# Maxima flipped by a VectorE transpose, with four transfers, a new drain order and sums copied in halves

### Which function is being tuned?

```python
x = x + 0.5 * ffn(layernorm(x))       # x is 16 x 512 x 128
x = x + attn(layernorm(x))            # 16 heads of 8
x = x + 0.5 * ffn(layernorm(x))

def ffn(x):                           # ternary weights, 128 -> 512 -> 128
    return gelu(x @ ternary(W1).T + b1) @ ternary(W2).T + b2

def attn(x):
    q, k, v = (split_heads(x @ w.T + b) for w, b in ((wq, bq), (wk, bk), (wv, bv)))
    p = softmax(q @ k.T / sqrt(16))   # over 512 keys
    return merge_heads(p @ v) @ wo.T + bo
```

### Which lines change?

- VectorE transposes a pair's stage of 128x32 itself, in blocks of 32x32, one unit after the pair's last maximum. The transpose and copy of the other two engines are gone, and with them their place in the ring. The flipped maxima lie as four pieces, and four transfers bring them to `q_rows`: two issued by SyncE, two by GpSimd.
- ScalarE copies a group's sums in two halves, and TensorE begins to turn the first half when it is there.
- The order of TensorE's work in the drain and in the tail is new, and VectorE adds the second half's residual of B before the statistics of the first half.

```diff
-TURN = 6
+FLIP = 4
...
-        m_stage = sb("m_stage", [P, 2, 2 * PARTS * T], F32R)
-        m_turned = sb("m_turned", [2 * PARTS * T, 2, P])
+        m_stage = sb("m_stage", [P, 2, BLOCK], F32R)
+        m_turned = sb("m_turned", [P, 2, BLOCK])
...
-        ring, place = [], {}
-        for k in range(UNITS + LEAD):
-            v, ago = divmod(k - TURN, UNITS_OF_PAIR)
-            largest = [("max", v)] if ago == 0 and 0 <= v < LAST_PAIR else []
-            scores = [("scores", k - LEAD, s) for s in range(2)] if k >= LEAD else []
-            ring += largest + scores if turned_at(k) is None else scores + largest
-        for n, what in enumerate(ring):
-            place[what] = n
+        ring = [(u, s) for u in range(UNITS) for s in range(2)]
+
+        def place(u, s):
+            return 2 * u + s
...
+        def wait_max(e, v):
+            e.wait_ge(m_in[v % 2], M_IN // 2 * (v // 2 + 1))
+            e.wait_ge(m_by_pool[v], M_IN // 2)
+
+        def max_transfer(e, v, n, landed):
+            g, hh = divmod(v, PAIRS)
+            to = q_rows[MAX_ROWS, g, hh, :].bitcast(F32).rearrange("r (j n i) -> r j n i", j=T, i=BLOCK)
+            e.dma_start(to[:, :, n, :], m_turned[n * BLOCK:n * BLOCK + 2 * PARTS * T, v % 2, :]).then_inc(landed, 16)
...
-                if v < LAST_PAIR:
-                    e.wait_ge(bank_used, place["max", v] + 1)
-                else:
-                    e.wait_ge(last_max_out, 1)
-                e.dma_start(q_rows[MAX_ROWS, g, hh, :].bitcast(F32).rearrange("r (j l) -> r j l", l=P),
-                            m_turned[:, v % 2, :]).then_inc(m_in[v], 16)
+                e.wait_ge(m_flipped, v + 1)
+                for n in range(2):
+                    max_transfer(e, v, n, m_in[v % 2])
...
+            def send_max(v):
+                e.wait_ge(m_flipped, v + 1)
+                for n in range(2, P // BLOCK):
+                    max_transfer(e, v, n, m_by_pool[v])
...
                 split_max(v)
                 if v == 0:
                     clear_rows(B, k_rows, slice(GROUPS - 1, GROUPS))
                     clear_rows(B, q_rows, slice(NG, NG + 1))
+                    send_max(v)
...
-            def max_out(n, v):
-
-                if v >= 2:
-                    e.wait_ge(m_in[v - 2], M_IN)
-                e.wait_ge(bank_filled, n + 1)
-                e.activation(m_turned[:, v % 2, :], ring_bank(n)[0:2 * PARTS * T, 0:P], ACT.Copy).then_inc(bank_used, 1)
...
-                e.activation(o_sb[:, :], shared[:, :], ACT.Copy).then_inc(o_out_done, 1)
-
-            for n, what in enumerate(ring):
-                if what[0] == "max":
-                    max_out(n, what[1])
-                    if what[1] == 0:
-                        parts_high(B, att[B].k_ps, k_parts, bk_c, att[B].k_hi, st_bank[1])
-                        whole_out(B, 1, st_bank[1])
-                        whole_out(B, 2, shared)
-                    continue
-                _, u, s = what
+                for cols in HALF:
+                    e.activation(o_sb[:, cols], shared[:, cols], ACT.Copy).then_inc(o_out_done, 1)
...
+            def flip_max(v):
+
+                e.wait_ge(m_low, v + 1)
+                if v >= 2:
+                    wait_max(e, v - 2)
+                e.transpose(m_turned[:, v % 2, :], m_stage[:, v % 2, :].bitcast(F32)).then_inc(m_flipped, 1)
...
+                    v, after = divmod(index - FLIP, UNITS_OF_PAIR)
+                    if v >= 0 and after == 0:
+                        flip_max(v)
...
-            e.wait_ge(last_max_turned, 1)
-            e.wait_ge(m_in[LAST_PAIR - 2], M_IN)
-            e.tensor_copy(m_turned[:, LAST_PAIR % 2, :], s_pair[0][0:2 * PARTS * T, 1, 0:P]).then_inc(last_max_out, 1)
+            flip_max(LAST_PAIR)
...
+            att_residual_piece(1, st_bank[1])
             statistics_piece(0)
-            att_residual_piece(1, st_bank[1])
...
-            def turn_max(v):
-
-                n = place["max", v]
-                ring_free(n)
-                e.wait_ge(m_low, v + 1)
-                e.transpose(ring_bank(n)[0:2 * PARTS * T, 0:P], m_stage[:, v % 2, :].bitcast(F32), ident[:, :])\
-                    .then_inc(bank_filled, 1)
...
-                e.wait_ge(o_out_done, g + 1)
                 for j in range(T):
+                    if j % (T // 2) == 0:
+                        e.wait_ge(o_out_done, 2 * g + j // (T // 2) + 1)
...
+            shifted(UNITS - 7, 0)
+            turn_attn(A, s_pair[0][:, 0, :])
             weighted(GROUPS - 2, 2)
-            e.wait_ge(s_used, len(taken))
-            e.wait_ge(m_low, LAST_PAIR + 1)
-            e.transpose(s_pair[0][0:2 * PARTS * T, 1, 0:P], m_stage[:, LAST_PAIR % 2, :].bitcast(F32), ident[:, :])\
-                .then_inc(last_max_turned, 1)
-            shifted(UNITS - 7, 0)
             shifted(UNITS - 7, 1)
             shifted(UNITS - 6, 0)
             shifted(UNITS - 6, 1)
-            turn_attn(A, s_pair[0][:, 0, :])
             shifted(UNITS - 5, 0)
+            weighted(GROUPS - 2, 3)
+            project_out(A, s_pair[0][:, 1, :])
             shifted(UNITS - 5, 1)
-            weighted(GROUPS - 2, 3)
-            e.wait_ge(last_max_out, 1)
-            project_out(A, s_pair[0][:, 1, :])
             shifted(UNITS - 4, 0)
             shifted(UNITS - 4, 1)
+            turn_o(GROUPS - 2, s_pair[0][:, 0, :])
             shifted(UNITS - 3, 0)
-            turn_o(GROUPS - 2, s_pair[0][:, 0, :])
             shifted(UNITS - 3, 1)
             shifted(UNITS - 2, 0)
             shifted(UNITS - 2, 1)
             weighted(GROUPS - 1, 0)
-            weighted(GROUPS - 1, 1)
             shifted(UNITS - 1, 0)
             shifted(UNITS - 1, 1)
+            weighted(GROUPS - 1, 1)
             turn(A, second, in_one(s_pair[0][:, 1, :]))
             weighted(GROUPS - 1, 2)
             weighted(GROUPS - 1, 3)
@@ -1121,15 +1117,15 @@
             hidden_low(A, second, range(0, 1))
             hidden_high(A, second, range(2, 3))
             turn_attn_piece(0, st_bank[2])
-            hidden_high(A, second, range(3, 4))
             hidden_low(A, second, range(1, 2))
             turn_attn_piece(1, shared)
+            hidden_high(A, second, range(3, 4))
             project_out_piece(0, st_bank[0])
-            ffn_out(A, second, in_one(st_bank[2]), (0,), range(0, 1))
             project_out_piece(1, st_bank[1])
             hidden_low(A, second, range(2, 3))
+            ffn_out(A, second, in_one(st_bank[2]), (0,), range(0, 1))
+            ffn_out(A, second, in_one(st_bank[2]), (0,), range(1, 2))
             hidden_low(A, second, range(3, 4))
-            ffn_out(A, second, in_one(st_bank[2]), (0,), range(1, 2))
             ffn_out(A, second, in_one(st_bank[2]), (0,), range(2, 3))
             turn_piece(0, shared)
             ffn_out(A, second, in_one(st_bank[2]), (0,), range(3, 4))
@@ -1137,8 +1133,8 @@
             hidden_piece(0, second[A].h_ready)
             ffn_out_piece(0, st_bank[1], range(0, 1))
             ffn_out_piece(0, st_bank[1], range(1, 2))
+            ffn_out_piece(0, st_bank[1], range(2, 3))
             hidden_piece(1, last.h_ready)
-            ffn_out_piece(0, st_bank[1], range(2, 3))
             ffn_out_piece(0, st_bank[1], range(3, 4))
             ffn_out_piece(1, st_bank[0], range(0, 1))
             ffn_out_piece(1, st_bank[0], range(1, 2))
```

More of the change, by code:

```diff
@@ L49, in build @@
     ROWS_IN = 16 * 2 * TERMS
-    M_IN = 16
+    BLOCK = 32
+    M_IN = 16 * (P // BLOCK)
     OF_GROUP = 2 * PAIRS * DH
@@ L172, in build @@
         k_first, q_first = sem("k_first"), sems("q_first", PAIRS)
-        rows_in, m_in = sems("rows_in", GROUPS), sems("m_in", GROUPS * PAIRS)
+        rows_in, m_in = sems("rows_in", GROUPS), sems("m_in", 2)
+        m_by_pool = sems("m_by_pool", GROUPS * PAIRS)
         rows_clear = sems("rows_clear", NB)
         s_ps, s_used = sem("s_ps"), sem("s_used")
-        last_max_turned, last_max_out = sem("last_max_turned"), sem("last_max_out")
-        m_high, m_low = sem("m_high"), sem("m_low")
+        m_high, m_low, m_flipped = sem("m_high"), sem("m_low"), sem("m_flipped")
         bank_filled, bank_used, pv_done = sem("bank_filled"), sem("bank_used"), sem("pv_done")
@@ L212, in score_bank @@
             return s_pair[n % 2]
-        drain = place["scores", UNITS - LEAD, 0]
+        drain = place(UNITS - LEAD, 0)
         drain_banks = [st_bank[(drain + n) % ST_BANKS] for n in range(ST_BANKS)] + [s_pair[1][:, s, :] for s in range(2)]
@@ L258, in load_max @@
             def load_max(v):
-                g, hh = divmod(v, PAIRS)
-                if v < LAST_PAIR:
-                    e.wait_ge(bank_used, place["max", v] + 1)
-                else:
-                    e.wait_ge(last_max_out, 1)
-                e.dma_start(q_rows[MAX_ROWS, g, hh, :].bitcast(F32).rearrange("r (j l) -> r j l", l=P),
-                            m_turned[:, v % 2, :]).then_inc(m_in[v], 16)
+                e.wait_ge(m_flipped, v + 1)
```

(38 more changed lines are left out.)

### What does the profiler show before the change?

One profiled execution on the slowest core, in us unless ns is written; L12 is line 12 of the kernel. 1 busy time (PEld: TensorE's weight loads), 2 busy tenths in 40 slices (PEclk: granted clock), 3 DMA queues, 4 the chain that ended last, 5 costly groups with the idle time before them and its releaser, 6 DMA issues.

```text
span 143.6 us, 3025 instructions; the slowest of 8 cores (142.5 to 143.6 us)
## 1 busy us (share of the span) xinstructions
PE 135.7 (94%) x1060; PEld 75.9 (53%) x1060; DVE 108.6 (76%) x187; ACT 106.8 (74%) x214; POOL 50.1 (35%) x85
## 2 busy tenths in 40 slices
PE   4969999998999999999999999999999999999992
PEld 4958997565544433433434343344343335359892
DVE  0784447996999998998999899899899525558711
ACT  4069347699798887887988889789699599865460
POOL 7839689876675631422110100101101100501600
PEclk9999999999999999999999999999999999999999
DMA  4940000103133223331231320000000000000012
GB/s 122 229 144 0 5 0 9 43 18 94 39 85 87 74 47 67 82 79 33 60 83 49 80 63 15 2 7 0 2 2 0 7 2 0 9 0 0 0 73 73
DMA packets 4551, 6.41 MB, mean 45 GB/s; under 512 B 1112, under 2 KB 1976, under 8 KB 4536
## 3 DMA queue, kind: packets, MB, share of 16 engines
q1 hardware_dynamic: 4536, 6.22, 16.9%
HBM read 1.78 MB, written 0.52 MB: 16 GB/s over the span
## 4 chain that ended last, share of the span: by engine, by line
PE 79%; ACT 10%; DMA 4%; issue 3%; DVE 2%; SPq 1%; ACTq 0%; DVEq 0%
PE shared L973 22%; PE st_bank L954 17%; PE s_pair L923 9%; PE st_bank L827 5%; DMA h<-in_w 4%; ACT probs L499 4%; PE s_pair L983 3%; PE st_bank L833 3%; PE st_bank L1044 3%; PE shared L827 2%; ACT o_sb L514 2%; PE s_pair L799 2%; PE s_pair L805 1%; PE st_bank L943 1%; ACT xn L428 1%
## 5 line engine op out<-in xcount | busy, mean ns | idle before, releaser
L669 DVE TENSOR_REDUCE row_max<-s_pair 128x2 f32<-128x1024 f32 x64 | 77.0, 1225 | 7.2 <-PE s_pair L923 6.0
L499 ACT ACTIVATE probs<-st_bank 128x512 f32<-128x512 f32 x122 | 65.9, 601 | 12.6 <-PE st_bank L954 9.2
L954 PE MATMUL st_bank<-q_rows,k_rows 64*128 64x512 f32 x122 | 44.4, 450 | 0.3 <-ACT probs L499 0.3
L923 PE MATMUL s_pair<-k_rows,q_rows 64*128 64x512 f32 x128 | 43.6, 453 | 0.2 <-DVE k_rows L615 0.2
L973 PE MATMUL shared<-probs,v_aug 128*32 128x256 f32 (+1 forms) x456 | 38.8, 417 | 0.0
L954 PEld LDWEIGHTS st_bank<-q_rows,k_rows 64*128 64x128 f32 x122 | 18.6, 184 | 22.3 <-ACT probs L499 13.0
L375 POOL CAST m_stage<-row_max 128x8 fp32r<-128x8 f32 x16 | 3.0, 189 | 58.8 <-DVE row_max L669 58.8
L973 PEld LDWEIGHTS shared<-probs,v_aug 128*32 128x32 f32 x456 | 9.2, 108 | 18.7 <-ACT probs L499 11.9
L923 PEld LDWEIGHTS s_pair<-k_rows,q_rows 64*128 64x128 f32 x128 | 17.3, 184 | 3.1 <-issue 1.3
L422 ACT ACTIVATE h<-s_pair,const 128x512 f32<-128x512 f32 x12 | 7.6, 689 | 5.1 <-PE s_pair L805 2.8
L314 POOL TENSOR_TENSOR rstd<-var_eps,minus_half 128x4 f32<-128x4 f32 x5 | 5.1, 1026 | 11.4 <-DVE var_eps L582 11.4
(11 more groups left out here) (144 smaller groups left out, 170.0 us busy)
## 6 DMA issues: line engine op xcount, KB each, us to landing
q_rows<-q_parts SPq DMA_DIRECT2D x28, 64.0 KB, 2.0
k_rows<-k_parts SPq DMA_DIRECT2D x28, 64.0 KB, 2.0
const<-in_consts SPq DMA_DIRECT2D x1, 640.0 KB, 6.6
res<-in_x SPq DMA_DIRECT2D x2, 256.0 KB, 3.8
h<-in_w SPq DMA_DIRECT2D x2, 256.0 KB, 5.8
q_rows<-m_turned SPq DMA_DIRECT2D x16, 8.0 KB
out<-res SPq DMA_DIRECT2D x1, 256.0 KB, 2.0
out<-res SPq DMA_DIRECT2D x2, 128.0 KB, 1.7
```

The source lines that it names most:

```text
L499: e.activation(probs[:, v % PROB_SLOTS, kt, s, :], ring_bank(n)[:, :], ACT.Exp, scale=SCALE)\
L669: e.tensor_reduce(row_max[:, v % 2, :, t], score_bank(n)[:, :, :], AX.X, ALU.max).then_inc(s_used, 1)
L923: i = e.matmul(score_bank(n)[:, s, :], q_rows[rows, g, hh, t * P:(t + 1) * P], k_rows[rows, g, hh, :], start=True, stop=True)
L954: e.matmul(ring_bank(n)[:, :], k_rows[rows, g, hh, kt * P:(kt + 1) * P], q_rows[rows, g, hh, :], start=True, stop=True).then_inc(bank_fill ...
```

### What were the times without the change?

| | us |
|---|---|
| median of 3 runs | 145.39 (145.33 to 145.43) |
| profiled execution, time | 145.41 |
| profiled execution, span of the slowest core | 143.6 |
| PE busy | 135.7 (94%) |
| DVE busy | 108.6 (76%) |
| ACT busy | 106.8 (74%) |
| POOL busy | 50.1 (35%) |

### Did it help?

The edit saved 0.62% of the run time.

Five runs took 143.79 to 145.03 us, median 144.76; the kernel before took 145.43 us beside them. The ratio is 0.9938, 95% interval 0.9913 to 0.9964, so 0.6% faster.

What follows compares the result with a forecast made beforehand. The prediction took VectorE to pace the kernel between about 44 and 112 us. Some +0.6 us over seven groups and -0.7 us in drain and tail summed to nearly nil; it predicted 145.1 us, range 144.2 to 146.4.

Steps and rivals of the forecast that it cites:

- the likeliest of three: Whole kernel: chances of 0.42 for faster, 0.27 for the same and 0.31 for slower.
- +0.6 us in the groups: Seven groups, each +0.09 us: VectorE's two transposes add 0.30 us, the idle time behind TensorE's flip saves 0.21 us.
- -0.7 us in drain and tail: After the groups: 0.28 us and perhaps 0.1 us off the drain, 0.3 us off the tail.
- which engine paces the groups: Between about 44 and 112 us: VectorE, with row maxima back to back at 1.23 us, 11.1 us a group.
- +0.09 us: Per group: 0.30 us for two VectorE transposes less 0.21 us of idle time behind TensorE's flip.
- The price of VectorE's transpose: Groups: two 128x32 transposes a group, 0.10 to 0.20 us each, likeliest 0.15, from an addition of 128x4 at 0.16.
- VectorE's idle 0.49 us behind the scaling: Each group: should mostly stay, as TensorE turns the sums only once VectorE has freed a bank.
- the copy in halves: Groups: ScalarE's copy of sums in two halves was to start TensorE's turn hardly sooner.
- Drain and tail: Drain: 0.28 us from the transpose, perhaps 0.1 us from the new order; tail: 0.3 us from earlier residuals.
- transpose of the last maxima: Drain: TensorE is busy without a break, so removing this transpose gains 0.28 us.
- adding both residuals first: Tail: the first half's low part no longer waits behind the second half's centring, a gain of 0.3 us.
- The way to the slow side: Between 39 and 44.4 us: busy GpSimd splits early maxima late, VectorE stalls a microsecond or more, giving 146.6 us.

### Why was the prediction nearly right in its time and wrong in its reason?

The forecast was 145.1 us (144.2 to 146.4), a little faster as the likeliest of three. Its own terms, +0.6 us in the groups and -0.7 us in drain and tail, add up to 145.3 us. Measured were 144.76 us against 145.43, ratio 0.9938 (0.9913 to 0.9964), and on a second chip 143.43 against 145.24 us, which is below the range. That the first time lay inside it is luck: from the first to the last maximum core 4 gained 3.0 us, where a loss of 0.6 was forecast, and a core on which TensorE stood still or ran at a lower clock took most of that back.

- **The main cause, and the step that failed: which engine paces the groups.** The forecast took VectorE for it, as its row maxima follow each other at 1.23 us. It was TensorE. With the whole change kept and one transpose of 128x16 per pair added on TensorE, which nothing waits for, the group went from 10.68 us back to 11.09, and the kernel to 145.26 us, the time of before (145.24). So TensorE's transposes were worth 0.21 us each: the group lost 0.42 us, where +0.09 us was forecast. The maxima came at 1.23 us because TensorE made scores at that pace. After the change, at 39 to 44 us, while TensorE has no values to weight yet, VectorE does four in 4.58 us, 1.15 each. Before it, from 37 us on, it did eleven in 12.92 us, 1.17 each: the sign, there before the change, that VectorE wasn't at its limit. These two rows are of the slowest cores, after and before:

```profile
39.09 4.58 DVE L674 TENSOR_REDUCE row_max<-s_pair 128x2 f32<-128x1024 f32 x4
```

```profile
36.98 12.92 DVE L669 TENSOR_REDUCE row_max<-s_pair 128x2 f32<-128x1024 f32 x11 [0.27 <-PE s_pair L923]
```

- **The price of VectorE's transpose** was given as 0.10 to 0.20 us. The row says 0.20, but the next maximum starts 0.13 us after it (90.71 to 90.84), and since VectorE had room it cost the kernel nothing that shows. The Trainium skill, "VectorE: DVE Perf Modes", section "The three transpose paths", says that this path turns 32x32 blocks only and writes to SBUF. This kernel agrees: four blocks instead of one tile of 16x128, hence four transfers for one, and no copy out of PSUM.
- **VectorE's idle 0.49 us behind the scaling was to stay, and the copy in halves to bring hardly anything.** Wrong. With the copy left whole (and the drain and tail in their old order) the group took 10.82 us and the 0.49 us were whole; in halves it took 10.68, and 0.32 us are left. Before the change ScalarE's copy hid one of the two flips; once that flip was gone, the copy became what TensorE waited for, 0.35 us. So 0.27 us of the group's gain come from moving the flip alone, and 0.15 need both.
- **Drain and tail** were given 0.4 and 0.3 us; they brought 0.13 and 0.11. The forecast took TensorE to pace the drain and counted its transpose of the last maxima, 0.28 us, as gained. With that transpose gone, but the sums copied whole and the order of before, the drain took 12.81 us for 12.78: in that stretch ScalarE's exponentials ran without a break and at the same distances as before. The drain's 0.13 us come from the new order and the copy in halves, which weren't taken apart. In the tail the pair of centrings (core 4) begins 6.78 us behind the last copy of sums, where it was 6.88 before: so adding both residuals first, with the tail's new order, brought 0.10 us of the 0.3.
- **The way to the slow side** was named on the wrong engine: a busy GpSimd was to hold up VectorE. VectorE never waited over 0.6 us for the split. But some transfers of the maxima land late, after up to 4.0 us where 1.7 is the median, and TensorE waits for them, up to 1.24 us in the profiled run. That is where the rest of that run's gain went. A core without such stops gained 2.8 us of span (143.1 to 140.3); the slowest core of the changed kernel took 1.6 us less than the slowest one before (142.0 and 143.6). The clock can fall as well: with the flip moved, the copy whole and the old order, a core stopped for 1.11 us and ran at a granted clock of 0.50 from 1.4 us after the stop, for 3.4 us; it took 143.5 us, where six others of that run took 141.4 to 142.5. The Trainium skill, "TensorE: Matmul & The Clock Gate", section "What's actually happening", says that the slow clock is the default and activity releases it. In that trace the clock did return while TensorE worked without a break. Stops of 1.0 to 1.2 us on other cores, there and in other runs, left it at 1.00.
- **Left open.** In each of the other four runs on the first chip one core had a mean clock of 0.976 and about 143 us. They have no trace, so that a stop of this kind began it is likely and not shown. Nor is it known why some transfers of the maxima land late. With the transfers of the query and key rows cut to a sixteenth of their bytes the kernel took 143.11 us, and there were stops at 42, 58 and 85 us all the same: at 42 and 85 us because a transfer took 2.4 to 3.5 us to land, and at 42 us a core that had issued it earlier than another stopped, where the other didn't. So it's neither the bytes of those transfers nor, in the main, the moment of issue. Their number stayed the same and wasn't tried.

### What carries over to other kernels?

An even pace on one engine doesn't say that this engine sets it: look for a stretch where its supplier has less to do, and see whether it goes faster there. The cleanest test of who paces is a small instruction that nothing waits for, added to one engine. And with eight cores what counts is the slowest: a change that shortens every core and makes it depend on transfers landing in time gives part of it back through the one core where one is late.

### What was not expected of the hardware?

- Maxima of 128x1024 with a recorded time of 1.225 us follow each other every 1.12 us when their input is ready (four last 4.58 us, so three distances 3.36 us): the recorded times overlap by some 0.1 us.
- A transfer of 2 KB issued by GpSimd landed after 1.7 us in the median, and once after 4.0 us. Its issue held GpSimd for 0.58 us each, 18.6 us in all.
- TensorE's clock fell to its lower level 1.4 us after the end of a stop of only 1.11 us, and on another core within a stop of 0.57 us, and was back after 3.4 us on both; elsewhere it held through stops of up to 1.24 us. That the stops brought it down is likely, and not shown.
